# The attention mask added by TensorE instead of VectorE, and one move in ScalarE's order

### Which function is being tuned?

```python
xn = layer_norm(x, norm_w, norm_b)
q = (xn @ q_w + q_b).reshape(Bx, Tx, H, -1)
k = (xn @ k_w + k_b).reshape(Bx, Tx, H, -1)
att = jnp.einsum('bnhl,bmhl->bnmh', q, k)
att = att + (1.0 - src_mask.reshape(Bx, 1, Tx, 1)) * -1000000.0
att = jax.nn.softmax(att, axis=2)
v = ((xn @ v_w + v_b) * src_mask[:, :, None]).reshape(Bx, Tx, H, -1)
y = jnp.einsum('bnmh,bmhl->bnhl', att, v).reshape(Bx, Tx, Dx)
e = jax.nn.silu(emb) @ emb_w + emb_b
scale, shift = jnp.split(e[:, None, :], 2, axis=2)
h = layer_norm(y, sb_norm_w, sb_norm_b) * (1.0 + scale) + shift
return x + jax.nn.silu(h) @ out_w + out_b
```

### What does the change do?

Ahead of step 0 GpSimd makes the term (mask - 1) * 1e6 for all sequences, splits it into three fp32r parts and writes them to DRAM; they come back as three rows at the start of each 32-row strip. TensorE then adds them to the scores in PSUM, with one product of 512 columns for each head whose stationary is three rows of ones. VectorE's additions, GpSimd's passes over the mask rows and the two broadcast mask loads of each pair of groups are gone. ScalarE makes the exponentials of head 2 ahead of the copy of `k` of the next step. Some small tiles move into others' room.

```diff
-        rep_rows = sb("rep_rows", [P, P])
-        norm_b_rep = sb("norm_b_rep", [P, KT, HD])
-        mask_row = [sb(f"mask_row{i}", [P, GB, P]) for i in (0, 1)]
+        mask_parts = [sb(f"mask_parts{i}", [P, GT], F32R) for i in (0, 1)]
+        mask_dram = nc.dram_tensor("mask_parts_dram", [3, SEQS, P], F32)
+        ones = sb("ones", [P, P], F32R)
...
@@ sync
-            def load_mask_row(g):
-                if g >= 2:
-                    sp.wait_ge(mask_added, HPT * KT * (g - 1))
-                sp.dma_start(mask_row[g % 2][:, :, :], mask[GB * g:GB * (g + 1), :].partition_broadcast(P)).then_inc(mask_in[g % 2], 16)
+            def load_mask_parts(g):
+                if g == 1:
+                    sp.wait_ge(mask_put, 16)
+                else:
+                    sp.wait_ge(score_done, KT * (g - 1))
+                for h in range(HPT):
+                    sp.dma_start(mask_parts[g % 2][HD * h:HD * h + 3, :].bitcast(F32),
+                                 mask_dram[:, GB * g:GB * (g + 1), :].rearrange("i b n -> i (b n)")).then_inc(mask_in[g % 2], 16)
...
-            load_mask_row(0)
...
-            load_mask_row(1)
...
-                if s % KT == 1 and 2 <= s // KT + 1 < G:
-                    load_mask_row(s // KT + 1)
+                if s % KT == 1 and s // KT + 1 < G:
+                    load_mask_parts(s // KT + 1)
@@ tensor, scores(s)
-                        last = mm(score[h][:, cols], q_T[rows, cols], k_T[rows, cols], start=True, stop=True,
-                                  tile_position=(HD * h, 0))
+                        mm(score[h][:, cols], q_T[rows, cols], k_T[rows, cols], start=(b == 0), stop=False,
+                           tile_position=(HD * h, 0), skip_group_check=True)
+                g = s // KT
+                if s == 0:
+                    pe.wait_ge(mask_first, 64)
+                elif s % KT == 0:
+                    pe.wait_ge(mask_in[g % 2], 64 * ((g + 1) // 2))
+                for h in range(HPT):
+                    rows = slice(HD * h, HD * h + 3)
+                    last = mm(score[h][:, :], ones[rows, :], mask_parts[g % 2][rows, :], start=False, stop=True,
+                              tile_position=(HD * h, 0), skip_group_check=True)
                 last.then_inc(score_done, 1)
@@ scalar
                 if within(s):
                     exponentials(s, 1)
+                    exponentials(s, 2)
                 if within(s + 1):
                     keep_k(s + 1)
-                if within(s):
-                    exponentials(s, 2)
@@ gpsimd
-            def mask_rows(g):
-                pool.wait_ge(mask_in[g % 2], 16 * (g // 2 + 1))
-                nc.gpsimd.tensor_scalar(mask_row[g % 2][:, :, :], mask_row[g % 2][:, :, :], -1.0, MASKED, ALU.add, ALU.mult).then_inc(mask_row_done, 1)
+            def split_mask():
+                rows = slice(C_MASK, C_MASK + SEQS)
+                term, rest = mask_terms[rows, 0, :], mask_terms[rows, 1, :]
+                hi, mid, lo = (mask_split[rows, i, :] for i in range(3))
+                pool.wait_ge(rstd1_done, GB)
+                pool.wait_ge(vec_in, 8 * 16)
+                nc.gpsimd.tensor_scalar(term, vec_rows[rows, :], -1.0, MASKED, ALU.add, ALU.mult).then_inc(mask_step, 1)
...
+                nc.gpsimd.dma_start(mask_dram[:, :, :].rearrange("i s n -> s i n"), mask_split[rows, :, :].bitcast(F32)).then_inc(mask_put, 16)
+                pool.wait_ge(mask_put, 16)
+                for h in range(HPT):
+                    nc.gpsimd.dma_start(mask_parts[0][HD * h:HD * h + 3, :].bitcast(F32),
+                                        mask_dram[:, 0:GB, :].rearrange("i b n -> i (b n)")).then_inc(mask_first, 16)
...
@@ vector, maxima(s, h)
-                V.tensor_tensor(score[h][:, :], score[h][:, :], mask_row[g % 2][:, :, :].rearrange("p b n -> p (b n)"),
-                                ALU.add).then_inc(mask_added, 1)
-                ve.wait_ge(mask_added, HPT * s + h + 1)
                 V.tensor_reduce(neg_max[:, s % 2, h * GB:(h + 1) * GB], score[h][:, :].rearrange("p (b n) -> p b n", b=GB),
                                 axis=AX_X, op=ALU.max, negate=True).then_inc(max_done, 1)
...
+            V.tensor_scalar(ones[:, :], ident[:, :], 0.0, 1.0, ALU.mult, ALU.add).then_inc(consts_done, 1)
```

More of the change, by code:

```diff
@@ L120, in cond_attention @@
         vec_rows = yT[0:64, 0:P]
+        norm_b_rep = yT[:, 3 * P:4 * P].rearrange("p (k j) -> p k j", j=HD)
+        rep_rows = probs[2][:, 0:P]
+        mask_terms = probs[0][:, 0:2 * P].rearrange("p (i n) -> p i n", n=P)
+        mask_split = probs[1][:, 0:3 * P].bitcast(F32R).rearrange("p (i n) -> p i n", n=P)
         cond_half = yT[:, P:P + ET * SEQS].rearrange("p (k s) -> p k s", s=SEQS)
@@ L147, in cond_attention @@
         v_done, v_added, v_masked = sem("v_done"), sem("v_added"), sem("v_masked")
-        mask_row_done = sem("mask_row_done")
-        score_done, mask_added, max_done, exp_done = (sem(n) for n in ("score_done", "mask_added", "max_done", "exp_done"))
+        mask_step, mask_put, mask_first = sem("mask_step"), sem("mask_put"), sem("mask_first")
+        score_done, max_done, exp_done = (sem(n) for n in ("score_done", "max_done", "exp_done"))
         probs_turned, probsT_done, av_done, yT_kept, y_turned, rsum_done, y_done = (sem(n) for n in ("probs_turned", "probsT_done", "av_done", "yT_kept", "y_turned", "rsum_done", "y_done"))
@@ L376, in _ @@
             pe.wait_ge(bias_kept, 3)
+            pe.wait_ge(consts_done, 5)
             def embed_parts(half):
@@ L612, in mask_v @@
                 nc.gpsimd.tensor_tensor(mine, mine, mask_tab[:, m:m + 1].broadcast_to([P, D]), ALU.mult).then_inc(v_masked, 1)
-            def mask_rows(g):
-                pool.wait_ge(mask_in[g % 2], 16 * (g // 2 + 1))
-                nc.gpsimd.tensor_scalar(mask_row[g % 2][:, :, :], mask_row[g % 2][:, :, :], -1.0, MASKED, ALU.add, ALU.mult).then_inc(mask_row_done, 1)
+            def split_mask():
[5 more added lines that the diff above has]
+                nc.gpsimd.tensor_scalar(term, vec_rows[rows, :], -1.0, MASKED, ALU.add, ALU.mult).then_inc(mask_step, 1)
+                pool.wait_ge(mask_step, 1)
+                nc.gpsimd.tensor_copy(hi, term).then_inc(mask_step, 1)
+                pool.wait_ge(mask_step, 2)
+                nc.gpsimd.tensor_tensor(rest, term, hi.bitcast(F32), ALU.subtract).then_inc(mask_step, 1)
+                pool.wait_ge(mask_step, 3)
+                nc.gpsimd.tensor_copy(mid, rest).then_inc(mask_step, 1)
+                pool.wait_ge(mask_step, 4)
+                nc.gpsimd.tensor_tensor(lo, rest, mid.bitcast(F32), ALU.subtract).then_inc(mask_step, 1)
+                pool.wait_ge(mask_step, 5)
+                nc.gpsimd.dma_start(mask_dram[:, :, :].rearrange("i s n -> s i n"), mask_split[rows, :, :].bitcast(F32)).then_inc(mask_put, 16)
[3 more added lines that the diff above has]
+                                        mask_dram[:, 0:GB, :].rearrange("i b n -> i (b n)")).then_inc(mask_first, 16)
             def bias_res(n):
@@ L632, in _ @@
             power(0, GB, var1, var1_done, rstd1, rstd1_done)
-            mask_rows(0)
+            split_mask()
             power(GB, 1, var1, var1_done, rstd1, rstd1_done)
@@ L647, in _ @@
                     bias_res(s - 5)
-                if s % KT == 2 and s // KT + 1 < G:
-                    mask_rows(s // KT + 1)
                 if s % KT == 0 and 1 <= s // KT:
@@ L700, in maxima @@
             def maxima(s, h):
-                g = s // KT
                 if h == 0:
-                    ve.wait_ge(mask_row_done, g + 1)
                     ve.wait_ge(score_done, s + 1)
-                V.tensor_tensor(score[h][:, :], score[h][:, :], mask_row[g % 2][:, :, :].rearrange("p b n -> p (b n)"),
-                                ALU.add).then_inc(mask_added, 1)
-                ve.wait_ge(mask_added, HPT * s + h + 1)
                 V.tensor_reduce(neg_max[:, s % 2, h * GB:(h + 1) * GB], score[h][:, :].rearrange("p (b n) -> p b n", b=GB),
```

### Where does the old version spend its time?

How to read it: one execution, slowest core, us unless ns; L and a number is a source line. 1 busy time by engine, 2 the same in 40 slices (tenths; PEclk the granted TensorE clock), 3 DMA queues, 4 the chain that set the end, 5 groups by cost and what they waited for, 6 DMA issues and landing times.

```text
span 588.7 us, 12223 instructions
## 1 busy us (share of the span) xinstructions
PE 554.9 (94%) x4579; PEld 438.2 (74%) x4579; DVE 474.6 (81%) x1048; ACT 347.3 (59%) x1301; POOL 153.9 (26%) x147
## 2 busy tenths in 40 slices
PE   2998989899999999999999999999999999998676
PEld 2676766678787887887888887888877887887454
DVE  5676788888888888988888888988888877888694
ACT  2716576666566656766565656765665656677521
POOL 1031101113333321333333222323333212312235
PEclk9999999999999999999999999999999999999999
DMA  8740321010110211121111211121111100011113
GB/s 245 270 157 19 134 75 62 19 37 19 55 55 20 73 55 55 45 65 55 55 34 41 72 55 56 37 72 55 38 37 55 37 24 33 19 55 37 54 37 107
DMA packets 19867, 37.13 MB, mean 63 GB/s; under 512 B 2049, under 2 KB 2113, under 8 KB 19809
## 3 DMA queue, kind: packets, MB, share of 16 engines
q1 hardware_dynamic: 19696, 36.31, 18.8%
q10 hardware_dynamic: 112, 0.03, 0.0%
HBM read 27.95 MB, written 8.39 MB: 62 GB/s over the span
## 4 chain that ended last, share of the span: by engine, by line
PE 91%; DVE 3%; ACT 3%; DMA 1%; POOL 1%; issue 1%; ACTq 0%
PE bank_b L245 30%; PE bank_a L245 29%; PE bank_t L311 10%; PE score L303 6%; PE bank_y L322 5%; PE bank_t L282 3%; PE bank_y L329 2%; PE bank_y L282 2%; DMA yT<-in_mask_BxS_ff_dram 1%; ACT probs L506 1%; PE bank_a L382 1%; PE bank_t L245 1%; POOL res L620 1%; POOL zT_lo L624 1%; PE bank_y L245 0%
## 5 line engine op out<-in xcount | busy, mean ns | idle before, releaser
L506 ACT ACTIVATE probs<-score,neg_max 128x128 f32<-128x128 f32 x512 | 180.0, 377 | 8.5 <-DVE neg_max L709 8.5
L506 ACT ACTIVATION_READ_ACCUMULATOR probs<-score,neg_max 128x1 f32 x512 | 111.6, 218 | 0.0
L607 POOL TENSOR_TENSOR rstd<-var,minus_half 128x1 f32<-128x1 f32 (+1 forms) x37 | 24.7, 667 | 260.6 <-DVE var L682 207.2
L709 DVE TENSOR_REDUCE neg_max<-score 128x4 f32<-128x512 f32 x128 | 88.5, 692 | 4.4
L706 DVE TENSOR_TENSOR score<-score,mask_row 128x512 f32<-128x512 f32 x128 | 88.5, 691 | 2.0 <-PE score L303 2.0
L311 PE MATMUL bank_t<-ident,probs 128*128 128x128 f32 x512 | 79.1, 277 | 8.7 <-ACT probs L506 6.6
L311 PEld LDWEIGHTS bank_t<-ident,probs 128*128 128x128 f32 x512 | 60.1, 140 | 28.4 <-DVE probsT L714 10.4
L612 POOL TENSOR_TENSOR v<-v,mask_tab 128x512 f32<-128x512 f32 x32 | 42.1, 1315 | 124.4 <-DVE v L698 124.4
L714 DVE COPY probsT<-bank_t 128x512 f32<-128x512 f32 x64 | 44.2, 690 | 28.7 <-PE bank_t L311 28.7
L524 ACT ACTIVATE hT_hi<-late 128x512 fp32r<-128x512 f32 x30 | 19.0, 632 | 76.2 <-DVE late L753 76.2
L512 ACT ACTIVATE probsT<-bank_t 128x512 f32<-128x512 f32 x64 | 37.9, 593 | 35.6 <-PE bank_t L311 35.6
(11 more groups left out here) (151 smaller groups left out, 1147.5 us busy)
## 6 DMA issues: line engine op xcount, KB each, us to landing
z<-in_x_dram SPq DMA_DIRECT2D x32, 256.0 KB, 2.7
res<-in_x_dram SPq DMA_DIRECT2D x32, 256.0 KB, 2.9
out_dram<-res SPq DMA_DIRECT2D x32, 256.0 KB, 2.0
late<-in_L_cond_emb_w_dram SPq DMA_DIRECT2D x2, 2048.0 KB, 7.7
mask_row<-in_mask_BxS_ff_dram SPq DMA_DIRECT2D x8, 256.0 KB, 3.8
y<-in_L_cond_q_w_dram SPq DMA_DIRECT2D x4, 256.0 KB, 7.9
v<-in_L_cond_k_w_dram SPq DMA_DIRECT2D x4, 256.0 KB, 6.9
late<-in_L_cond_v_w_dram SPq DMA_DIRECT2D x4, 256.0 KB, 7.5
```

The source lines that it names most:

```text
L506: last = act_fn(probs[h][:, cols], score[h][:, cols], ACT.Exp, bias=neg_max[:, s % 2, c:c + 1], accum_out=exp_sum[:, s % 2, c:c + 1])
L709: V.tensor_reduce(neg_max[:, s % 2, h * GB:(h + 1) * GB], score[h][:, :].rearrange("p (b n) -> p b n", b=GB), axis=AX_X, op=ALU.max, negat ...
```

### How long did it take before?

| | |
|---|---|
| median of 3 runs | 591.12 us (590.36 to 591.72) |
| the profiled execution | 590.55 us, span 588.7 us |
| TensorE (PE) busy | 554.9 us, 94% of the span |
| VectorE (DVE) busy | 474.6 us, 81% |
| ScalarE (ACT) busy | 347.3 us, 59% |
| GpSimd (POOL) busy | 153.9 us, 26% |
| PE on the chain that ended last | 91%; DVE 3%, ACT 3%, DMA 1%, POOL 1%, issue 1% |

### What did the forecast say?

The prediction took TensorE, busy without a gap between 150 and 450 us, to set the time: 591.1 + 8.8 (mask products) - 6 (early waits) - 2 (later idle time) - 1.4 (last step) = 590.5 us, range 587.0 to 597.0.

### What happened to the run time?

Change in run time: +0.51%.

| | before | after |
|---|---|---|
| median | 591.33 us (590.36 to 591.72) | 593.85 us (592.67 to 595.22) |
| ratio, 95% interval | | 1.0051 [1.0029, 1.0074] |
| profiled execution, span | 590.55 us, 588.7 us | 592.67 us, 590.8 us |
| PE busy | 554.9 us | 561.9 us |
| DVE busy | 474.6 us | 388.3 us |

The kernel became slower, by 2.5 us between the medians and by half a per cent in the ratio, where 0.6 us less was forecast. VectorE lost 86 us of work, and TensorE gained 7.

A forecast was written before the change was run, and what follows sets the result against it.

The forecast's parts named there:

- the early gain: Early steps, where TensorE idles 6.6 us for ScalarE's exponentials: new order and earlier maxima were to gain 6 us.
- the later one: From 450 to 550 us perhaps 2 us of TensorE's idle time, and in the last step 1.4 us, were to return.
- the cost of the products: Four mask products in each of 32 steps, side by side in about 0.275 us a step, were to add 8.8 us.
- One after another: Strongest case for slower: each step's four mask products run serially, 32 x 0.93 = 30 us, time about 611 us.
- VectorE's relief would help in the early steps: Early steps: earlier maxima were to let the exponentials start sooner, as part of the 6 us gained.
- 2 us of the idle time from 450 to 550 us: TensorE idles 4 us from 450 to 550 us, of which perhaps 2 us were to return.
- 1.4 us in the last step: Last step: about two VectorE additions of 0.69 us lie on the path, and removing them was to gain 1.4 us.
- the mask's trip through DRAM: Ahead of step 0: GpSimd's round trip through DRAM was to end before the first scores; no time was added for it.

### Why was the prediction wrong: one wait of two was removed, and one idle time counted twice?

The main cause of the slower time: TensorE was busy without a gap from 150 to 450 us before the change, and four more products were put into each of its 32 steps. They lengthened a step from 16.67 to 16.90 us, 7.5 us in all, and with them left out and everything else of the change kept, the kernel took 586.92 us in place of 593.85. Against this stood gains of about 3.0 us in the early steps and 1.7 in the last: 591.3 + 7.5 - 3.0 - 1.7 = 594.1, against 593.85 measured. Whole runs say the same: with the move of the exponentials alone the kernel took 3.4 us less than before, with all of the change but its products 4.5 us less, and the products added 6.9. The prediction had the early gain 3.0 us too high and the later one 1.7, and the cost of the products 1.3 too high as well, which hid a part of the error: the time fell into the stated range, and it moved the other way.

**That the products would be paid in full, side by side: right, the term 1.3 us too large, and near in part by luck.** The prediction took one round of the scores, 0.275 us, for the four products of a step, 8.8 us in all. They took 0.235, the price of one product of 512 columns (2.80 us for twelve). One after another they would have taken 0.93. A round of the scores is eight instructions of 128 columns in fp32, and the mask takes four of 512 columns in fp32r; no row from before showed that the two cost alike. The Trainium skill, "TensorE: Matmul & The Clock Gate", section "Measured speedup vs the span model", gives a speedup of 3.07 for four products of 32 rows in four row strips at 512 columns, which would make an estimate of 4 x 0.233 / 3.07 = 0.30 us a step. This trace shows 4 x 0.233 / 0.235, close to 4, for products of three rows, and the measurement decides. The products also added no second pause for the change between small and full tiles: the turn behind them took 0.59 us before and after, where a turn among full products takes 0.44. "TensorEngine Tiling (Array Packing)" of the Trainium skill, section "Key Properties", says that changing the tiling mode drains TensorE. The 0.59 agrees with a drain at that place, and the scores, which kept their 1.10 us, with none between them and the mask products; no run shows that the 0.15 us is a drain.

**That the early waits would give 6 us: wrong, and the largest error.** TensorE's 6.6 us of waiting for exponentials in steps 0, 2, 4 and 5 did vanish, but 3.6 us came back as a wait for VectorE to copy the previous head's turned exponentials out of the same PSUM bank. The prediction had priced a wait by the one thing that the view of waits names for it, and that is the thing that came last. In step 4 the copy had ended 0.01 us before the exponentials, so taking them away gave 0.1 us there, and about 1.0 in each of the other three. The early gain was 3.0 us; with 3 in place of 6 the sum would have come out slower, at 593.5. With head 2 turned into another bank in those four steps, and the rest of the change kept, those waits were gone and the ratio to the kernel before fell from 1.0051 to 1.0001: nearly the whole loss.

**That VectorE's relief would help in the early steps: wrong.** With the mask moved to TensorE but ScalarE's order left as it was, the early waits were 6.6 us, as before, and the kernel took 598.6 us. With ScalarE's order changed and the mask left on VectorE, the early waits were 3.6 us, as after the whole change, and it took 588.05 us. The change was thus two changes of opposite sign: the move of the exponentials gained, and the mask products lost more than twice as much.

**That 2 us of the idle time from 450 to 550 us and 1.4 us in the last step would return: counted twice.** All 3.95 us of that idle time lay in the last step and behind it (1.48, 1.04 and 1.43 us, from 542.6 us on). After the change the same three waits were 1.24, 0.71 and 0.31 us, so 1.7 us came back in place of 3.4. Here VectorE's relief does show: four additions had stood between its maxima on the chain, and with the mask still on VectorE the third wait stayed at 1.44. In rows, before:

```profile
544.04 1.08 PE L322 MATMUL bank_y<-probsT,v 128*32 128x128 f32 x32 [1.48 <-ACT probsT L512]
...
546.16 0.66 PE L329 MATMUL bank_y<-ident,yT 128*128 128x128 f32 x4 [1.04 <-ACT yT L516]
...
549.61 0.66 PE L311 MATMUL bank_t<-ident,probs 128*128 128x128 f32 x4 [1.43 <-DVE probsT L714]
```

and after:

```profile
547.53 1.08 PE L339 MATMUL bank_y<-probsT,v 128*32 128x128 f32 x32 [1.24 <-ACT probsT L530]
...
549.32 0.66 PE L346 MATMUL bank_y<-ident,yT 128*128 128x128 f32 x4 [0.71 <-ACT yT L534]
...
551.65 0.66 PE L328 MATMUL bank_t<-ident,probs 128*128 128x128 f32 x4 [0.31 <-DVE probsT L743]
```

**That the mask's trip through DRAM would not hold up the first scores: right.** GpSimd's last read was issued by 19.4 us and such a read took 4.8, and the scores began at 33.7 us with no wait for it. The scores' start, 0.7 us earlier in the profiled run than before, is no gain: three other kernels with the same preparation (without the products, with ScalarE's old order, with head 2 in another bank) started them at 34.6 to 35.4 us, as the landing of the small vectors moved between 5.5 and 7.2 us.

### What carries over to other kernels?

Here work moved from an engine with room to spare to the one without gaps cost its full time, 0.235 us a step, though four products ran in the time of one; the relief of the other engine was worth only what the busy engine had waited for it, 1.7 us of 86. Before a wait is counted as a gain, look at what else the waiting instruction needs and when that was ready: the second of them bounds what comes back. And when a change has two parts, price and try them apart, as here the small one gained 3.4 us and the large one lost about 7.

### What did the runs show that was not expected?

TensorE's clock fell in the last 50 us of every profiled run, where the engine waits between short bursts, and not by the same amount: the lowest stretch of 10 us had 0.90 before the change, 0.83 after it and 0.73 with the mask alone. The run with head 2 in another bank shows it in the windows (the third column from the right is the granted clock):

```profile
450.00:540.00 90.00, 90.00 (x803) 71.68 (x803) 55.39 (x125) 59.15 (x234) 22.34 (x18) 1.00 0.11 35
540.00:550.00 10.00, 8.04 (x97) 6.58 (x96) 7.67 (x18) 7.36 (x33) 2.50 (x2) 0.85 0.16 52
550.00:560.00 10.00, 6.79 (x62) 5.32 (x61) 3.96 (x9) 3.78 (x11) 2.49 (x2) 0.84 0.15 54
560.00:570.00 10.00, 7.26 (x33) 5.51 (x32) 8.27 (x27) 1.26 (x2) 1.55 (x2) 0.79 0.12 40
```

and in the chain of the same run:

```profile
541.41 0.45 PE bank_t L331 x4
...
547.76 0.85 PE bank_t L331 x4
```

Four turns of the same shape took 0.45 us at 541.41 and 0.85 at 547.76, twice as long, so the clock was at the lower of its two levels (1.2 in place of 2.4 GHz) there; ahead of it TensorE had waited twice within 5 us, 1.24 and 0.71 us. This run's last stretch took 48.8 us, against 46.5 after the change, where the windows show 1.00 from 540 to 560 and 0.83 from 560 to 570. It is 2.3 us, nearly as much as the whole effect of the change. After the change TensorE had waited the same 1.24 and 0.71 us in that place, and its clock stayed at 1.00; why it fell in one run and not in the other, no run shows.
